# Moving V units, modulation products and column sums to other places in a fused adaLN transformer block

**Trace summary.** The page is one execution under the profiler, slowest core; times in us unless marked ns, Lnnn a source line. Parts: engine busy times, 40 slices in busy tenths (PEclk is TensorE's granted clock), DMA queues, the critical chain, the costliest instruction groups (busy, mean ns, idle before and its releaser), DMA issues.

```text
span 480.1 us, 7794 instructions; the slowest of 8 cores (476.6 to 480.1 us)
## 1 busy us (share of the span) xinstructions
PE 459.0 (96%) x2810; PEld 280.0 (58%) x2810; DVE 346.4 (72%) x530; ACT 226.6 (47%) x447; POOL 330.1 (69%) x271
## 2 busy tenths in 40 slices
PE   8799998999999999999999999999999999899997
PEld 7656544544545445445455455455544676789997
DVE  3767788687888789778878878978757532869532
ACT  1444544544465544645445456345553424179740
POOL 2343368579889989989998998988999918014200
PEclk9999999999999999999999999999999899899999
DMA  6700110001200020120120011011004602000001
GB/s 179 243 1 1 60 52 0 1 1 46 56 2 33 16 54 0 46 56 2 45 52 5 0 47 46 0 46 46 3 0 110 201 0 84 5 1 2 22 23 45
DMA packets 13622, 19.64 MB, mean 41 GB/s; under 512 B 5768, under 2 KB 9360, under 8 KB 13328
## 3 DMA queue, kind: packets, MB, share of 16 engines
q1 hardware_dynamic: 13280, 19.08, 13.3%
q10 hardware_dynamic: 304, 0.07, 0.1%
HBM read 13.70 MB, written 1.11 MB: 31 GB/s over the span
## 4 chain that ended last, share of the span: by engine, by line
PE 75%; DVE 12%; DMA 4%; ACT 4%; issue 3%; SPq 1%; POOL 0%; DVEq 0%; ACTq 0%
PE O L788 19%; PE T L743 15%; PE M L555 8%; PE T L756 5%; PE M L603 5%; DVE mxp L1217 5%; PE R L509 4%; PE T L630 4%; PE M L630 3%; PE T L538 3%; DMA mrows<-top 2%; PE R L630 2%; DMA wd<-in_w_down 2%; PE R L603 1%; PE T L570 1%
## 5 line engine op out<-in xcount | busy, mean ns | idle before, releaser
L1093 POOL TENSOR_TENSOR acc<-acc,Pt 128x512 f32<-128x512 f32 x192 | 248.3, 1314 | 25.7 <-ACT Pt L948 14.5
L948 ACT ACTIVATE Pt<-T 128x512 f32<-128x512 f32 x256 | 135.8, 605 | 153.5 <-PE T L756 153.4
L1217 DVE TENSOR_REDUCE mxp<-M 128x2 f32<-128x1024 f32 x120 | 147.0, 1225 | 54.5 <-PE M L555 51.2
L788 PE MATMUL O<-Pt,Vp 128*64 128x512 f32 x512 | 125.6, 608 | 0.0
L788 PEld LDWEIGHTS O<-Pt,Vp 128*64 128x64 f32 x512 | 30.9, 137 | 61.0 <-issue 39.8
L555 PE MATMUL M<-k_high,q_high 64*128 64x512 f32 x250 | 58.7, 452 | 6.1 <-DVE mxp L1217 5.5
L555 PEld LDWEIGHTS M<-k_high,q_high 64*128 64x128 f32 x250 | 24.3, 183 | 63.4 <-DVE mxp L1217 32.8
L1093 POOL TENSOR_TENSOR acc<-Pt 128x512 f32<-128x512 f32 x32 | 41.7, 1324 | 16.4 <-ACT Pt L948 16.4
L743 PE MATMUL T<-q_high,k_high 64*128 64x512 f32 x256 | 51.8, 400 | 0.6 <-ACT Pt L948 0.6
L743 PE MATMUL T<-q_high,k_low 64*128 64x512 f32 x256 | 50.6, 391 | 0.0
L743 PE MATMUL T<-q_low,k_high 64*128 64x512 f32 x256 | 50.4, 389 | 0.0
(11 more groups left out here) (202 smaller groups left out, 696.5 us busy)
## 6 DMA issues: line engine op xcount, KB each, us to landing
Vp<-VS SPq DMA_DIRECT2D x8, 512.0 KB, 3.0
rb<-inverse_sums SPq DMA_DIRECT2D x14, 256.0 KB, 4.1
w_sb<-in_w SPq DMA_DIRECT2D x8, 256.0 KB, 6.8
xt<-in_x SPq DMA_DIRECT2D x2, 512.0 KB, 8.3
wp<-in_w_pair SPq DMA_DIRECT2D x8, 128.0 KB, 4.2
cos_sin<-in_rope SPq DMA_DIRECT2D x1, 1024.0 KB, 9.2
VS<-in_w_mod SPq DMA_DIRECT2D x1, 1024.0 KB, 13.1
wo<-in_w_out SPq DMA_DIRECT2D x1, 1024.0 KB, 6.1
```

Source lines behind the costliest of these rows:

```text
L788: mm = pe.matmul(OB[DH * h:DH * h + DH, :], Vp[u][:, k, DH * h:DH * h + DH], Pt[:, (2 * i + h) % P_RING, :], start=(k == 0), stop=(k == NT ...
L948: act.activation(Pt[:, j % P_RING, :], bank[:, :], ACT.Exp, scale=SCALE).then_inc(t_used, 1)
L1093: added = pool.tensor_tensor(sl, Pt[:, (j - 2 + h) % P_RING, :] if k == 1 else sl, Pt[:, (j + h) % P_RING, :], ALU.add)
L1217: dve.tensor_reduce(mxp[:, part, at:NT:TPH, m % 2], MM[:, :, :], AX.X, ALU.max).then_inc(m_used, 2)
```

**Starting point.**

| what | value |
|---|---|
| median of three runs | 480.87 us |
| profiled execution | 481.92 us, span 480.1 us on the slowest core |
| TensorE (PE) busy | 459.0 us, 96% |
| VectorE (DVE), ScalarE (ACT), GpSimd (POOL) busy | 72%, 47%, 69% |
| granted TensorE clock, mean over the core | 0.993 |
| PE busy in 60:70, 70:80, 80:90, 90:100 us (inside step 0) | 9.11, 9.09, 8.92, 8.62 us |
| PE busy in 400:410, 410:420, 420:430 us (tail), granted clock | 9.47, 8.33, 8.91 us; 1.00, 0.83, 1.00 |
| PE waits in 60:110 us | maxima for DVE 3.1 us, maxima for ACT 0.6 us, V for ACT 0.5 us |

**Computes.**

```python
mod = (silu(c) @ wmod).reshape(B, 6, 1, 256)          # sa, ca, ga, sb, cb, gb
ga, gb = sign(ga) * max(|ga|, 0.25), sign(gb) * max(|gb|, 0.25)
h  = layernorm(x) * (1 + ca) + sa
a  = layernorm(h) * ln_scale + ln_bias
c_q, c_kv = a @ w_down_q.T, a @ w_down_kv.T            # 256 -> 128
q, k = rope(c_q @ w_up_q.T), rope(c_kv @ w_up_k.T)     # 16 heads of 64
v  = c_kv @ w_up_v.T
out = softmax(q k^T / 8) v                             # 1024 x 1024 scores a head
x  = x + ga * (out @ w_out.T + h)
h3 = layernorm(x) * (1 + cb) + sb
W1' = W1 + scale * m1(h3);  W2' = W2 + scale * m2(h3)  # outer products of 16 tokens
x  = x + gb * (gelu(h3 @ W1'.T + b1) @ W2'.T + b2)     # 256 -> 1024 -> 256
```

**Modification.** The late modulation products (two banks of T) move from before the first eight maxima to behind `max_rows`. As their weights must outlive the first eight V units, they are loaded into rows 4 to 6 of VS. The four V units that stood behind `max_rows` go into step 0, which now holds eight, at slots 6, 10, 14, 18, 21, 22, 26 and 30 of 32. In the tail the output projection of quarter 1 is cut into its two token tiles, and the column sums of the second half stand between them. The wait for the last pair's normalised values comes only before the product of the last head pair. On VectorE the column inverse and the normalisation come ahead of the first two pieces of the added weights, and statistics 1 and shift 1 move up; on ScalarE norm 1 comes before the first gelu.

```diff
-V_EARLY, V_LATE, V_RATE = 0, 12, 100
+V_EARLY, V_LATE, V_RATE = 0, 8, 100
...
+V_IN_FIRST = [[(slot, "v", V_LATE + n)] for n, slot in enumerate((6, 10, 14, 18, 21, 22, 26, 30))]
-    dve_item("rotated", NEXT + 1) + dve_item("low", NEXT + 1) + B[0] + [(17, "v", V_LATE), (18, "v", V_LATE + 1)] + product(18, NEXT + 3) + \
-    B[1] + dve_item("rotated", NEXT + 3) + B[2] + dve_item("low", NEXT + 3) + B[3] + [(21, "v", V_LATE + 2), (22, "v", V_LATE + 3)] + \
+FIRST = OWN[0] + OWN[1] + product(2, NEXT + 2) + OWN[2] + dve_item("rotated", NEXT + 2) + V_IN_FIRST[0] + \
+    OWN[3] + dve_item("low", NEXT + 2) + OWN[4] + product(7, NEXT + 0) + OWN[5] + V_IN_FIRST[1] + \
...
-TAIL_PE = [("back", 0), ("out", 1), ("column", 1), ("inverse", 1), ("out", 2), ("ffn1", 0), ("turn", 1), ("out", 3),
+TAIL_PE = [("back", 0), ("out part", 0), ("column", 1), ("out part", 1), ("inverse", 1), ("out", 2), ("ffn1", 0), ("turn", 1), ("out", 3),
-TAIL_M = [("out", 1), ("column", 1), ("inverse", 1), ("out", 2), ("out", 3)] + [("ffn2", n) for n in range(5)]
-TAIL_DVE = [("h3_low", 0), ("out", 1), ("column", 1), ("lora", 0), ("inverse", 1), ("lora", 1), ("w_low", 0), ("w_low", 1),
-            ("statistics", 1), ("out", 2), ("shift", 1), ("statistics", 2), ("lora", 2), ("shift", 2), ("hidden", 0),
+TAIL_M = [("column", 1), ("out", 1), ("inverse", 1), ("out", 2), ("out", 3)] + [("ffn2", n) for n in range(5)]
+TAIL_DVE = [("h3_low", 0), ("column", 1), ("out", 1), ("inverse", 1), ("lora", 0), ("lora", 1), ("statistics", 1), ("w_low", 0),
+            ("w_low", 1), ("shift", 1), ("out", 2), ("statistics", 2), ("lora", 2), ("shift", 2), ("hidden", 0),
...
-TAIL_ACT = [("back", 0), ("w_high", 0), ("w_high", 1), ("gelu", 0), ("norm", 1), ("gelu", 1), ("turn", 1), ("norm", 2),
+TAIL_ACT = [("back", 0), ("w_high", 0), ("w_high", 1), ("norm", 1), ("gelu", 0), ("gelu", 1), ("turn", 1), ("norm", 2),
...
-        wm = VS[:, 0:3, :].rearrange("p a s -> p (a s)").rearrange("p (k n) -> p k n", k=KD)
+        wm = VS[:, 4:7, :].rearrange("p a s -> p (a s)").rearrange("p (k n) -> p k n", k=KD)
...
-                pe.wait_ge(m_used, M_AT["inverse", NP - 1, TPQ * q // TPH] + 1)
                 for t in parts:
                     for f in range(NP):
+                        if f == NP - 1:
+                            pe.wait_ge(m_used, M_AT["inverse", NP - 1, TPQ * q // TPH] + 1)
...
+            pe.wait_ge(wv_split, 2)
+            for n in range(V_EARLY):
+                v_of(*V_UNITS[n])
+            for n in range(MAXIMA // 2):
+                maxima(0, n)
+                for unit in V_UNITS[V_EARLY:V_LATE][n * V_RATE // 100:(n + 1) * V_RATE // 100]:
+                    v_of(*unit)
+            max_rows(0, 0)
             pe.wait_ge(wm_rest_in, 16)
             bank = t_bank("mod", 0, 1)
...
             mod_row(bank, slice(D, 2 * D), 5 * D).then_inc(t_ready, 1)
-            pe.wait_ge(wv_split, 2)
...
-            max_rows(0, 0)
-            for unit in V_UNITS[V_EARLY:V_LATE][MAXIMA // 2 * V_RATE // 100:]:
-                v_of(*unit)
```

More of the change, by code:

```diff
@@ L84 @@
     maxima_items("max1", 0, (16, 18.5, 19, 21, 22.5, 23, 25, 27, 29, 31))
-FIRST = OWN[0] + OWN[1] + product(2, NEXT + 2) + OWN[2] + dve_item("rotated", NEXT + 2) + \
-    OWN[3] + dve_item("low", NEXT + 2) + OWN[4] + product(7, NEXT + 0) + OWN[5] + \
-    dve_item("rotated", NEXT + 0) + OWN[6] + dve_item("low", NEXT + 0) + OWN[7] + ROWS2 + product(14, NEXT + 1) + \
-    dve_item("rotated", NEXT + 1) + dve_item("low", NEXT + 1) + B[0] + [(17, "v", V_LATE), (18, "v", V_LATE + 1)] + product(18, NEXT + 3) + \
-    B[1] + dve_item("rotated", NEXT + 3) + B[2] + dve_item("low", NEXT + 3) + B[3] + [(21, "v", V_LATE + 2), (22, "v", V_LATE + 3)] + \
-    product(22, AFTER + 2) + B[4] + dve_item("rotated", AFTER + 2) + B[5] + dve_item("low", AFTER + 2) + B[6] + B[7] + \
-    B[8] + ROWS1 + product(30, AFTER + 0) + B[9]
+V_IN_FIRST = [[(slot, "v", V_LATE + n)] for n, slot in enumerate((6, 10, 14, 18, 21, 22, 26, 30))]
+FIRST = OWN[0] + OWN[1] + product(2, NEXT + 2) + OWN[2] + dve_item("rotated", NEXT + 2) + V_IN_FIRST[0] + \
+    OWN[3] + dve_item("low", NEXT + 2) + OWN[4] + product(7, NEXT + 0) + OWN[5] + V_IN_FIRST[1] + \
+    dve_item("rotated", NEXT + 0) + OWN[6] + dve_item("low", NEXT + 0) + OWN[7] + ROWS2 + V_IN_FIRST[2] + \
+    product(14, NEXT + 1) + dve_item("rotated", NEXT + 1) + dve_item("low", NEXT + 1) + B[0] + V_IN_FIRST[3] + \
+    product(18, NEXT + 3) + B[1] + dve_item("rotated", NEXT + 3) + B[2] + dve_item("low", NEXT + 3) + V_IN_FIRST[4] + \
+    B[3] + V_IN_FIRST[5] + product(22, AFTER + 2) + B[4] + dve_item("rotated", AFTER + 2) + B[5] + \
+    dve_item("low", AFTER + 2) + B[6] + V_IN_FIRST[6] + B[7] + B[8] + ROWS1 + V_IN_FIRST[7] + product(30, AFTER + 0) + B[9]
 A = maxima_items("max2", EARLY, (1, 3, 5, 7, 9, 10.5))
@@ L200, in t_order @@
         units += [("turn_h", k, half) for k in range(KD)]
-    units += [(what, 0, 3) for what in ("proj", "swap")] + [("mod", 0, 1), ("mod", 0, 2)]
-    units += [("v", t, f) for t, f in V_UNITS[:V_ROWS]] + [("rows", 0, 0)] + [("v", t, f) for t, f in V_UNITS[V_ROWS:V_LATE]]
+    units += [(what, 0, 3) for what in ("proj", "swap")]
+    units += [("v", t, f) for t, f in V_UNITS[:V_ROWS]] + [("rows", 0, 0)] + [("mod", 0, 1), ("mod", 0, 2)]
     for p in range(NP):
@@ L927, in _ @@
             first_high(1)
+            for n in range(V_LATE):
+                if n == FIRST_V:
+                    first_high(2)
+                take_v(*V_UNITS[n])
+            take_rows(0, 0)
             bank = filled("mod", 0, 1)
@@ L932, in _ @@
                 .then_inc(t_used, 1)
[L933 to L938, removed]
             for p in range(NP):
```

**After the run.** New time over old: 1.0153, so slower.

The changed kernel takes 489.56 us (median of 4 runs, 485.31 to 491.8) against 481.49 us for the kernel before in the same session. The ratio is 1.0153, 95% interval 1.0096 to 1.021. The forecast was 478.8 us with a range of 476.4 to 481.0. Runs in which the cores of one die were clearly slower at a lower clock are left out of every ratio and interval, but not of the medians. Four experiments (gap filled, modulation products alone moved, modulation products put back, tail alone) ran on a chip on which the kernel before itself spread widely (median 486.28 us, lowest 480.38). Their ratios are taken against that spread and make a kernel look better than its time does beside the 481.49 and 481.96 us of the kernel before in the two other sessions. So those four are also read by their times and by landmarks of each core.

What follows compares the result with a forecast made beforehand. The prediction took TensorE, 96% busy, to bound the kernel in head and tail, so only its waits and clock could be won back. It summed 480.9 + 1.0 (head) - 3.1 (tail) = 478.8 us, range 476.4 to 481.0.

Steps and rivals of the forecast that it cites:

- the 2 us of idle time: Head: without the modulation products, TensorE waits for the rotated queries from 42.23 to about 44.2 us.
- step 0 only 0.2 us later: Head: step 0 begins 0.2 us later, with 3.5 us of modulation products replacing 2.76 us of V units before it.
- the forecast's strongest case for a slower kernel: Head: the idle 2 us lowers the granted clock (1.7 us) and step 0 absorbs no V units (2.0 us more): 482.5 us.
- their 3.5 us: Head: the modulation products take 3.5 us behind the transpose of maxima, in place of four V units, 2.76 us.
- 0.8 us for four more V units: Step 0: 2.76 us more of products, partly filling TensorE's 4.3 us idle between 60 and 100 us; the rest costs 0.8 us.
- -3.1 us: Tail: the whole tail's sum, -1.95 - 1.7 + 0.9 + 0.7 - 1.1 = -3.1 us, all reaching the end.
- forecast 0.9: Tail: 0.9 us given back, as the column sums at 404.6 us precede the end of GpSimd's last addition at 405.5 us.
- forecast 0.7: Tail: the first feed-forward layer waits perhaps 0.7 us for the first weights' low part, as VectorE takes added weights later.
- The 1.7 us of clock: Tail: quarter 2's 32 products return from 8.70 us at a granted clock of 0.83 to 7.0 us, gaining 1.7 us.

**Why the prediction was wrong.**

**Main cause.** The kernel with the whole change takes 489.56 us (490.16 us when run again) where the kernel before takes 481.49 us. The late modulation products had filled the time in which TensorE would wait for the first pair's rotated queries. With them moved away, it idles 2.04 us, and within 3 us after it resumes the granted clock is 0.50: 1.2 in place of 2.4 GHz. Step 0 then starts at 69.0 us on the slowest core and not at 60.2 us. On that core the clock is low for 13.7 us and, after a break, for another 4.8 us before step 0; half of that is 9.2 us, an estimate of the work lost, against 8.8 us measured. Three things show the cause. With the modulation products moved alone the kernel took 491.73 us, the whole loss. The whole change with nine useless matmuls in that gap took 484.62 us, 5 us less than without them. And in the three profiled executions with the open gap (the change twice, the modulation products moved alone once) the clock fell behind it on 21 of 24 cores; with the gap filled, or with the modulation products in their old place, it fell at that point on none.

**The gap was foreseen, its price was not.** The forecast had the 2 us of idle time and expected step 0 only 0.2 us later; the fall of the clock had no term in its sum. It stood only in the forecast's strongest case for a slower kernel, at 1.7 us, a size taken from the tail of the kernel before. This is the step that failed. The fall in the tail lasted 3.4 us on that core (412.5 to 415.9 us); behind the gap the clock stayed low for 3.4 to 24 us, by core and execution. Even that case, 482.5 us, was 7 us too low. By the times of the runs the open gap costs the slowest core 5 us (489.56 and 490.16 us, against 484.62 us with it filled). It costs the median core less: the median of the eight spans is 483.2 and 484.1 us with the gap open and 480.5 us with it filled (median over the runs). The rest is spread between the cores, as the kernel's time is that of the slowest. The Trainium skill, page "TensorE: Matmul & The Clock Gate", section "What's actually happening", says that the array's clock is gated by how busy the engine has been of late. The traces here agree, with products 0.23 us apart ahead of the fall and 0.42 us apart behind it.

**A second fall was overlooked.** The forecast charged the modulation products behind the transpose of the maxima with their 3.5 us and no more. In their new place they stand behind a wait of 0.76 us, and eight of them have a single column. With the gap filled, the clock fell there on all eight cores, for 3.4 to 6.9 us. In the kernel before they follow dense work without a wait, and it fell on none. This goes with the 484.62 us that remain with the gap filled, where the whole change with these products in their old place took 482.32 us on the same chip. No run takes the wait or the products of one column away by themselves.

**V units in step 0.** The forecast put 0.8 us for four more V units of 0.69 us there, since TensorE was idle 4.3 us in this step. The steps grew by 3.25 us in the median (by 4.55 us in the second execution), so in the sum nothing was absorbed. The units hardly stand where the engine waits: on core 4 it waited 3.0 us for the reductions of the maxima around step 0 before the change and 2.5 us after. Moved alone the four units make the kernel slower (485.79 us, ratio 1.0072), because they also had covered the way of the negated maxima to their rows; without cover TensorE waits 2.0 us for this transfer, and on five of eight cores the clock falls behind it. In the change itself the modulation products cover the transfer.

**The tail.** The forecast was -3.1 us. The waits came out nearly as forecast: 0.91, 1.04 and 1.09 us were replaced by 1.09 us for the last addition (forecast 0.9) and 0.73 us for the first weights' low part (forecast 0.7). The 1.7 us of clock, which the forecast expected back with the waits gone, came back only on some cores, as the new wait of 1.09 us was followed by a fall on the others. In the changed kernel four cores took 77.0 to 77.1 us for the tail and four 78.7 to 78.8 us, against a median of 79.8 us before. So the tail gains 2.7 us where the clock holds and 1.0 us where it doesn't, and 0.9 us from slowest core to slowest core; in the second execution of the change the tail of the slowest core took 79.5 us, no less than before. The new tail alone took 480.56 us, ratio 0.9889, interval 0.9816 to 0.9963, against a kernel before that was unsteady on that chip; two of its eight cores had the fall.

**The sum in place of the forecast's**, slowest core to slowest core of the two profiled executions: start of step 0 +8.8 us where the forecast had +0.2, steps +1.9 where it had +0.8, tail -0.9 where it had -3.1. Together that is +9.8 us (480.1 to 489.9 us).

**Left open.** Why the clock stays low for 3.4 us on one core and for 24 us on another behind the same gap, no run here tells, nor why it didn't fall on 3 of 24. The start of step 0 lay between 61.5 and 69.0 us within one execution. The kernel before has falls of 3.4 us too, on five cores between 20 and 26 us and on five near 375 to 383 us, and nothing here tells what brings them on.

**What to carry to other kernels.**

Before moving work out of a stretch, ask what TensorE does in its place. If it is a wait of even 2 us in the middle of dense work, count not only the wait but also the work behind it at half clock, which here lasted 3.4 to 24 us, and take the worst core, as the slowest one sets the time. Work that seems only to stand in the way may be the cover of a wait on another engine (here the rotation) or of a transfer (here the maxima, with the V units as cover); find the moment at which the next input is ready, and move only what doesn't uncover it. Where nothing useful fits, a few matmuls on constants can hold the clock: here nine of them, 2.17 us in a gap of 2.04 us, gave back 5 us.

**What was not expected of the hardware.**

The length of a gap did not settle its price. Behind a gap of 2.04 us the clock was low for 6.8 us on some cores and for 24 us on others in the same execution. Gaps of 1.09 and 1.11 us in the tail, before 1.92 us of single-column products, left the clock at full speed on core 0 and at half on core 4, so that sixteen equal products took 3.70 us and 5.39 us. A wait of only 0.76 us ahead of single-column products was also followed by a fall, on all eight cores of the kernel with the gap filled (on core 0 the wider modulation products behind them took 3.76 us in place of 1.83 us). All the falls named here have in common that TensorE had waited, or had run products of one column, just ahead of them.
